# Holding back the second query chunk and all later loads until x has landed

## What was changed

Before SyncE issues query chunk 1, it waits until both sequences of x have landed. The first half of query chunk 0 (SyncE) and its second half (ScalarE) are issued as before; everything behind them on SyncE comes after the wait.

```diff
                 for c, chunk in enumerate(CHUNKS):
                     if STAGED_BEFORE[c] > 0:
                         slot_free(CHUNKS[max(k for k in range(c) if STAGE_OF[k] == STAGE_OF[c])])
+                    if chunk == ("wq", 1):
+                        sp.wait_ge(sem["x_loaded"], 16)
+                        sp.wait_ge(sem["x1_loaded"], 16)
                     source = sources[chunk[0]](chunk[1]) if chunk[0] in sources else a["attn"][place[chunk]]
                     if chunk == ("wq", 0):
                         sp.dma_start(stage(chunk)[:, 0:KT * TOK], source[:, 0:KT * TOK]).then_inc(sem["first_half"], 16)
```

## What the kernel has to compute

```python
def _L0_attn_ref(hidden_states, Wq, Wk, Wv, Wg, Wd, Wo):   # H = 16, HKV = 4, HD = 128
    q_flat = hidden_states @ Wq
    k_flat = hidden_states @ Wk
    v_flat = hidden_states @ Wv
    gate = q_flat @ Wg
    delta = v_flat @ Wd
    bias = (jax.nn.sigmoid(gate) * delta).transpose(0, 2, 1)
...
    scores = jnp.einsum('bngqd,bnkd->bngqk', q, k) * scale
    logits = scores + bias[:, :, None, None, :]
    allowed = causal[None, None, None] & (bias > 0)[:, :, None, None, :]
    logits = jnp.where(allowed, logits, neg)
    p = jax.nn.softmax(logits, axis=-1)
...
x = x + _L0_attn_ref(_layernorm(x, axis=-1), ...)
x = x + _L0_xattn_ref(_layernorm(x, axis=-1), ctx_1024, ...)
x = x + _L0_ffn_ref(_layernorm(x, axis=-1), ...)
```

## Baseline

| | |
|---|---|
| time, median of 3 | 196.43 us (196.42 to 196.62) |
| the profiled execution's own time | 197.88 us |
| span in its profile (slowest core, core 3) | 196.1 us |
| spans of the 8 cores | 193.8 to 196.1 us |
| PE busy | 189.7 us (97%) |
| ACT, DVE, POOL busy | 132.9, 147.8, 107.6 us |
| moved by DMA | 29.61 MB, mean 151 GB/s |
| granted TensorE clock | 1.000 (one core 0.999) |

### Profiler output for the unedited kernel

The page is one execution under the profiler, slowest core; times in us unless marked ns, Lnnn a source line. Parts: engine busy times, 40 slices in busy tenths (PEclk is TensorE's granted clock), DMA queues, the critical chain, the costliest instruction groups (busy, mean ns, idle before and its releaser), DMA issues.

```text
span 196.1 us, 4074 instructions; the slowest of 8 cores (193.8 to 196.1 us)
## 1 busy us (share of the span) xinstructions
PE 189.7 (97%) x1450; PEld 175.5 (90%) x1450; DVE 147.8 (75%) x277; ACT 132.9 (68%) x312; POOL 107.6 (55%) x103
## 2 busy tenths in 40 slices
PE   7989999999999999999999999999999999899994
PEld 7688799988897988789899999999999999899993
DVE  2634779989998675888778768788895993899761
ACT  2378776898889856689699655396674775575530
POOL 2264747839196287564842521759763867386300
PEclk9999999999999999999999999999999999999999
DMA  4999998853500000630000089717899999941001
GB/s 79 303 335 308 343 326 211 229 196 110 160 2 0 3 0 0 212 128 0 0 0 3 2 239 288 279 23 212 216 203 419 331 193 222 248 101 53 2 3 53
DMA packets 11077, 29.61 MB, mean 151 GB/s; under 512 B 1264, under 2 KB 5424, under 8 KB 11056
## 3 DMA queue, kind: packets, MB, share of 16 engines
q1 hardware_dynamic: 10768, 28.95, 51.0%
q10 hardware_dynamic: 288, 0.39, 0.5%
HBM read 29.01 MB, written 0.33 MB: 150 GB/s over the span
## 4 chain that ended last, share of the span: by engine, by line
PE 71%; DMA 12%; DVE 6%; ACT 5%; issue 3%; SPq 1%; DVEq 0%; ACTq 0%
PE bank L123 18%; PE bank L125 16%; PE bank L124 16%; DMA s_shares<-weight_table 8%; PE bank L1116 5%; DMA s_stage<-attn 4%; PE bank L1203 4%; PE bank L1130 3%; PE bank L1257 3%; ACT s_probs L591 2%; PE bank L1090 2%; PE bank L1050 1%; DVE bank L871 1%; DVE s_voL L742 1%; DVE s_normed L810 1%
## 5 line engine op out<-in xcount | busy, mean ns | idle before, releaser
L493 POOL TENSOR_TENSOR s_probs<-s_probs,s_rinv 128x512 f32<-128x512 f32 (+1 forms) x17 | 16.8, 990 | 19.2 <-DVE s_rinv L777 19.1
L499 POOL TENSOR_TENSOR s_item_rstd<-s_sums,s_neghalf 128x4 f32<-128x4 f32 x16 | 16.1, 1010 | 12.3 <-DVE s_sums L805 12.0
L654 ACT ACTIVATE s_silu<-bank 128x512 f32<-128x512 f32 x16 | 9.5, 598 | 11.5 <-PE bank L125 11.5
L871 DVE TENSOR_TENSOR bank<-s_act,s_shares 128x512 f32<-128x512 f32 x13 | 14.2, 1101 | 3.7 <-issue 3.7
L505 POOL TENSOR_TENSOR s_wgu3L<-s_raw,s_wgu3H 128x512 fp32r<-128x512 f32 x8 | 11.8, 1494 | 7.6 <-ACT s_wgu3H L625 7.6
L614 ACT ACTIVATE s_normed<-bank 128x512 f32<-128x512 f32 x16 | 9.6, 598 | 4.8 <-PE bank L1203 2.8
L805 DVE TENSOR_REDUCE s_sums<-s_normed 128x4 f32<-128x516 f32 x16 | 10.9, 684 | 2.5 <-ACT s_normed L614 2.3
L859 DVE TENSOR_TENSOR s_act<-bank,s_silu 128x512 f32<-128x512 f32 x16 | 10.9, 684 | 2.4 <-PE bank L125 2.3
L591 ACT ACTIVATE s_probs<-s_probs,s_nmax 128x128 f32<-128x128 f32 x32 | 12.4, 393 | 0.3 <-DVE s_nmax L773 0.3
L505 POOL TENSOR_TENSOR s_wgu2L<-s_raw,s_wgu2H 128x512 fp32r<-128x512 f32 x8 | 10.7, 1364 | 3.1 <-ACT s_wgu2H L625 3.1
L810 DVE TENSOR_TENSOR s_normed<-bank,s_item_rstd 128x512 f32<-128x512 f32 x16 | 10.9, 680 | 1.9 <-POOL s_item_rstd L499 1.8
(11 more groups left out here) (278 smaller groups left out, 797.4 us busy)
## 6 DMA issues: line engine op xcount, KB each, us to landing
s_raw<-experts SPq DMA_DIRECT2D x16, 768.0 KB, 13.8
s_stage<-attn SPq DMA_DIRECT2D x16, 512.0 KB, 9.4
s_stage<-fold SPq DMA_DIRECT2D x8, 384.0 KB, 4.5
s_shares<-weight_table SPq DMA_DIRECT2D x8, 384.0 KB, 12.7
s_stage<-attn ACTq DMA_DIRECT2D x1, 256.0 KB, 6.4
s_stage<-attn SPq DMA_DIRECT2D x1, 256.0 KB, 6.2
s_stage<-ctx SPq DMA_DIRECT2D x1, 256.0 KB, 8.5
s_raw<-shared SPq DMA_DIRECT2D x1, 256.0 KB, 14.4
```

The source lines that it names most:

```text
L493: nc.gpsimd.tensor_tensor(probs, probs, unit_slot("rinv", u)[:, heads_of(i)].unsqueeze(2).to_broadcast(list(probs.shape)), ALU.mult).then_ ...
L499: nc.gpsimd.tensor_tensor(item_slot("item_rstd", r), item_slot("sums", r), s["neghalf"][:], ALU.pow).then_inc(sem["item_rstd_ready"], 1)
L871: nc.vector.tensor_tensor(share_ps[d % 2][:], s["act"][:, d % ACT_RING, :], s["shares"][:, FIRST_SLOT[k] + d - BATCHES[k][0]].rearrange("p ...
```

## Timing with the edit

New time over old: 1.0073, so slower.

The kernel became slower. Median 198.25 us against 196.74 us for the kernel before, eight runs each; the ratio is 1.0073, with a 95% interval of 1.0046 to 1.0099. The profiled execution took 198.87 us; its slowest core is again core 3, with a span of 197.1 us (before 196.1), and the eight spans run from 193.7 to 197.1 us. DMA moved the same 29.61 MB, and the granted TensorE clock is 0.999 to 1.000.

A forecast was written before the change was run, and what follows sets the result against it. TensorE was taken to set the end (busy 97% of the span). The second chunk 0.4 to 1.2 us sooner, TensorE's gain limited to 0.7 us idle plus up to 0.2 from x, summed to minus 0.5: 196.0 us, range 195.4 to 197.0.

The forecast's parts named there:

- The bytes held back are small, and x and chunk 0 have the queues to themselves: Start-up loads: engines moved 16 GB/s from 4 to 4.5 us, so held-back loads would have moved few bytes early.
- very little: Forecast transfer cost of issuing the second query chunk 2.5 us later, once both parts of x are there.
- 0.9 MB at 350 GB/s from 5.5 us, about 1 us to completion, so chunk 1 lands at 9.1 to 9.9: Second query chunk: with 0.4 MB of followers, 2.6 us transfer, landing 9.1; with 0.3 MB of first chunk left, 9.9.
- Against 10.28 us that is 0.4 to 1.2 us sooner: Second query chunk's landing at 9.1 to 9.9 set against 10.28 us before, ahead of the third query product.
- A gain of up to 0.7 us of idle time: TensorE before the third query product: can take only its 0.7 us idle, plus up to 0.2 if x lands sooner.
- Later chunks have slack, no other split waits: Loads behind the second query chunk: no other split waits for a landing in this stretch.
- The strongest way to the other side: Late issue meets the poor 3 to 5.5 us rate again; chunk lands 11.3, TensorE loses 1.0 us: 197.4; slower 0.26.

## Looking back

### Why the prediction missed

The prediction was 196.0 us, in a range of 195.4 to 197.0, a gain of about 0.5 us; the kernel took 198.25 us, 0.73% more than before.

**The main cause.** While SyncE holds everything behind query chunk 0 until x has landed, only 0.77 MB are queued, and the stream of weights comes back slowly from that. Averaged over the eight cores, it has moved as much as before by 6 us (0.81 against 0.83 MB), and 0.19 MB less by 11 us (2.20 against 2.39); at the 313 GB/s that the kernel before moved between 6 and 11 us, that is 0.6 us. TensorE is late by about as much: 0.70 us in the mean of the cores at 128 us, and 0.61 us in the mean of all core spans in a second timing. The four profiles with chunk 0 alone ahead of this wait, with either order on ScalarE, had moved 2.17 to 2.27 MB by 11 us; the four of the kernel before and of the wait one chunk later 2.37 to 2.42. With one more chunk (512 KB) queued ahead of the wait, the bytes are back (2.37 and 2.42 MB) and the time is that of the kernel before (ratios 1.0016 and 0.9989), although all that follows is issued nearly as late. With the key chunk in the queues instead of query chunk 1, the same wait cost little or nothing: mean spans of 195.82 us with it and 195.86 without (196.15 with three late runs counted). With a longer wait, for chunk 0 as well, 1.75 MB had moved by 11 us and the kernel was 0.83% slower than before. One run doesn't fit by itself: with two of ScalarE's steps exchanged the changed kernel moved just as few bytes (2.17 MB) in a job with a granted clock of 0.81 from 18 to 20 us, and cost 0.04 us of mean span there, against 0.52 where the clock was 1.00.

**"The bytes held back are small, and x and chunk 0 have the queues to themselves": right up to 6 us, with little gain.** On the core that was read, the rate from 4 to 4.5 us rose from 16 to 340 GB/s and x was there at 3.40 instead of 4.02 us. In the mean of the eight cores the rate from 4 to 5 us fell from 182 to 118 GB/s, x came 0.14 us sooner, and by 6 us hardly any bytes were missing (0.81 against 0.83 MB). That the transfer costs "very little" was wrong behind that.

**"0.9 MB at 350 GB/s from 5.5 us, about 1 us to completion, so chunk 1 lands at 9.1 to 9.9": the terms were wrong, the sum held by luck.** The 350 GB/s were read from a window of the kernel before, 7 to 8 us, of one core that had been loading for five microseconds. With the change the mean from 6 to 11 us was 278 GB/s (2.20 less 0.81 MB in 5 us), against 313 before; by that rate the 0.9 MB take 3.2 us and not 2.6. The microsecond to completion was too long: with the longer wait SyncE issued again 0.4 to 0.6 us after the last bytes of chunk 0. The two errors nearly cancel. Chunk 1's split began at 8.79 us on the core that was read, even sooner than hoped, and at 9.42 in the mean.

**"Against 10.28 us that is 0.4 to 1.2 us sooner": the step that failed first.** The 10.28 us are the start of chunk 1's split on one core of the kernel before, the latest of eight. The mean before was 9.15 us, and against that the same 9.1 to 9.9 are no gain. Measured over the cores, chunk 1 came 0.27 us later with the change, and 0.69 us later in the second timing (9.90 against 9.21 with the wait one chunk later).

**"A gain of up to 0.7 us of idle time": true of one core only.** The slowest core's 0.7 us gap before the third product did vanish. But the other seven had chunk 1 at 8.37 to 9.41 us, so there was little to gain on them. Its row was an unlucky draw: in the second timing's profile the late cores are 3 and 4, with the wait one chunk later none is.

**"Later chunks have slack, no other split waits": wrong, and the step by which the loss came in.** It was read from the same core, where chunk 2 was split at 11.72 us with no wait because chunk 1 had been late; on three of the other cores of the kernel before, ScalarE waited 0.2 to 0.95 us for chunk 2. With chunk 1 sooner and the stream behind it later, ScalarE waited 2.85 us for chunk 2 on that core, and TensorE 1.90 us behind ScalarE. Over the cores chunk 2 is split 0.64 us later. Taking ScalarE's copy of a product out from behind that split gave back only 0.09 of the 0.61 us, within the error, so what counts is mainly the data's lateness and not ScalarE's order.

**The strongest way to the other side** was told as: the poor rate at the start is met again after the late issue, chunk 1 lands a microsecond late, 197.4 us. That was the right direction and close to the mechanism, but chunk 1 was late by 1.0 us or more only on single cores, and in the first timing the size was too small. With the change the time lay 1.5 us above before in the first timing and 0.7 in the second (medians), while the mean core lost 0.6 in the second. The time is that of the slowest of eight, and the loads land with a wider spread, chunk 2 over 2.5 instead of 1.5 us. In the second timing that added little: the slowest core of a run was 0.77 us later in the mean, the mean core 0.61. What made up the rest of the 1.5 us in the first isn't known. In the second timing 10 of 96 core spans were 196.0 us or more, 8 of 208 before, 1 of 96 with the wait one chunk later.

**What stays open.** The queues need not be empty for the stream to stop: on the slowest core of the first profile nothing moved from 5.4 to 6.0 us, with chunk 1 issued since 4.05 and some 65 KB of it or its followers already moved. And only part of the loss is idle DMA engines: from 6 to 7 us their mean busy share over the cores was 0.85 with the change (first profile) and 1.09 before, and they moved 261 instead of 311 GB/s. But from 8 to 10 us the share was 0.97 and 0.95 with the change and 0.96 and 0.96 before, and still they moved 252 and 251 GB/s instead of 287 and 336: the packets took longer. In the second profile of the change this is less clear (294 and 270 GB/s at a share of 1.00 and 0.88). Why packets take longer some microseconds after the queues ran low, no run isolates. Cores that start again together and get in each other's way would fit, and so would an uneven restart of the 16 engines; neither was tried. The Trainium skill, "DMA: Bandwidth & Descriptors", section "Issuing engines are not separate DMA queues", says that transfers from the different issuing engines run on the same 16 DMA engines and interleave; the trace of the kernel before agrees: on core 3 the half of chunk 0 that SyncE issued was there 6.2 us after its issue, and the half that ScalarE issued at the same time 6.4 us after. The two timings of the change differ as well (1.0073 and 1.0031, with intervals that overlap, the second just holding 1), so its cost is known only as some 0.3 to 0.7%.

### What to carry to other kernels

Holding back loads so that urgent ones have the queues to themselves is only free while enough stays queued for the length of the wait and of the restart: here 0.77 MB for a wait until 4 us was too little, and 1.28 MB was enough. Don't take the rate of a stream in full flow for one that starts again (350 GB/s were expected, 278 came). When the metric is the slowest of several cores, read the arrival of a load on all of them: the slowest core's gap is a draw (10.28 us on it, 9.15 in the mean), and a change that widens the spread can cost more than it moves the mean.

### What the hardware showed beside

- From an issue into empty queues to the first bytes passed between 0.9 and 2.0 us. With the longer wait, read in windows of 0.1 us, it was 0.9 to 1.0 us on five cores, 1.4 on one and 1.95 on two; one of these two issued at 7.15 us, and its window from 8 to 9 us still shows 0 GB/s.
- A late load can cost twice. In the second profile of the change, on the core where TensorE stood for 3.14 us (until 13.96), the granted clock then fell to 0.50, its lower level of 1.2 GHz, in the windows from 16 to 18 us, and matmuls there followed each other in 0.21 us instead of 0.12. On the core of the first profile where it stood for 1.90 us the clock stayed at 1.00. The Trainium skill, "TensorE: Matmul & The Clock Gate", section "Loop structure matters more than you think", tells of the same pattern, a wait for a DMA after which TensorE runs cold, and the trace of that core agrees with its 0.50.
- In the job with the longer wait the granted clock from 18 to 20 us was 0.81 on all 24 profiled cores of three kernels (the wait one chunk later, and ScalarE's two steps exchanged with the change and without it), on cores with and without a gap in TensorE's work, where the other jobs show 1.00 on nearly every core. With the longer wait it was 1.00 on six of eight cores. The kernel before took 200.52 us there instead of 197.01 and 196.74. A loss of half a microsecond at the start was hardly to be seen: with the change and ScalarE's steps exchanged, the mean span was 0.04 us above before in that job and 0.52 us in the next. That the clock is the reason isn't shown.
